# Taking a group's attention outputs out of PSUM ahead of the next maxima on VectorE

### What does this kernel compute?

```python
# block 0, 8 heads of 40: the main attention, and a small one whose keys and values are x itself
hs = _mha(x @ Wq, enc @ Wk, enc @ Wv)              # 512 queries, 1020 keys
ca_hs1 = _mha(ca_q1, x, x)                         # 192 distinct queries, 512 keys
ca_hs2 = _mha(ca_hs1 @ Wq, ca @ Wk_ca, ca @ Wv_ca) # 4 keys
x = (hs + ca_hs2) @ Wout + b_out + x
# block 1, 20 heads of 16: self-attention, cross-attention, gated feed-forward
h1 = _ln(x);  x = _attn(h1, h1, q1, k1, v1, o1) + x    # 512 queries, 512 keys
h2 = _ln(x);  x = _attn(h2, ctx, q2, k2, v2, o2) + x   # 512 queries, 1024 keys
h3 = _ln(x);  a, g = split(h3 @ ff_w1 + ff_b1);  x = a * gelu(g) @ ff_w2 + ff_b2 + x
```

### Which lines change?

Where a step carries the first part of the normalisation (the transposition out of PSUM), VectorE now does it as the first thing in the step. Before, it came after the step's first item, and so also after `part_maxima`, where a group's maxima ended in that step. The other three parts stay where they were. A step without chunks of maxima is the same as before. The change stands in `maxima` within `dve_attention`, so that it holds for all four attentions.

```diff
         def maxima(chunks, normalising=None):
 
+            if normalising is not None and normalising[1] == 0:
+                normalise(*normalising)
+                normalising = None
             for c in chunks:
                 ended, items = st.chunk(c)
                 if ended is not None:
```

### Where does the old version spend its time?

How to read it: one execution, slowest core, us unless ns; L and a number is a source line. 1 busy time by engine, 2 the same in 40 slices (tenths; PEclk the granted TensorE clock), 3 DMA queues, 4 the chain that set the end, 5 groups by cost and what they waited for, 6 DMA issues and landing times.

```text
span 958.1 us, 11352 instructions
## 1 busy us (share of the span) xinstructions
PE 861.1 (90%) x4148; PEld 470.2 (49%) x4148; DVE 624.0 (65%) x1178; ACT 470.4 (49%) x682; POOL 65.6 (7%) x87
## 2 busy tenths in 40 slices
PE   4669989999989999989988789999999998789998
PEld 3656744444456675333333544333333332468988
DVE  4244647777673637788774678999999981657141
ACT  4423444445542541555556503766766768456031
POOL 2200001300004021000000300000000000030000
PEclk9877999999997996788789865999999999879999
DMA  6938667532310073122107140222222000500000
GB/s 218 272 106 236 212 183 236 160 101 65 106 42 22 21 247 117 44 66 60 43 1 133 47 129 1 51 52 51 51 51 51 2 1 2 233 1 1 28 1 28
DMA packets 30966, 83.18 MB, mean 87 GB/s; under 512 B 5172, under 2 KB 9212, under 8 KB 28606
## 3 DMA queue, kind: packets, MB, share of 16 engines
q1 hardware_dynamic: 30110, 79.71, 29.2%
q0 software_dynamic: 800, 2.73, 1.0%
HBM read 56.12 MB, written 25.89 MB: 86 GB/s over the span
## 4 chain that ended last, share of the span: by engine, by line
PE 60%; DVE 25%; DMA 6%; ACT 4%; issue 3%; POOL 1%; SPq 1%; DVEq 0%; ACTq 0%; POOLq 0%
PE PS L858 17%; PE PS L801 12%; DVE maxp L960 11%; PE PS L1366 8%; PE PS L553 8%; PE PS L838 6%; DVE negm L960 4%; PE PS L1378 4%; PE PS L1190 3%; DVE turned L990 2%; DMA k_d<-split 2%; DMA ca_nat<-in_ca 2%; ACT probs L924 1%; DMA w_v<-in_Wv 1%; DVE out_t L1009 1%
## 5 line engine op out<-in xcount | busy, mean ns | idle before, releaser
L924 ACT ACTIVATE probs<-PS 128x1024 f32<-128x1024 f32 (+1 forms) x336 | 311.2, 971 | 166.2 <-PE PS L838 161.4
L960 DVE TENSOR_REDUCE maxp<-PS 128x1 f32<-128x512 f32 x448 | 281.2, 679 | 55.2 <-PE PS L801 54.1
L801 PE MATMUL PS<-k_sl,q_sl 48*128 48x512 f32 (+3 forms) x640 | 267.4, 502 | 21.7 <-DMA q_sl<-q_d 11.0
L801 PEld LDWEIGHTS PS<-k_sl,q_sl 48*128 48x128 f32 (+2 forms) x640 | 122.9, 206 | 203.5 <-DVE maxp L960 120.5
L838 PE MATMUL PS<-q_sl,k_sl 50*128 50x512 f32 (+3 forms) x672 | 208.1, 443 | 8.4 <-ACT probs L924 5.2
L960 DVE TENSOR_REDUCE negm<-PS 128x1 f32<-128x512 f32 (+1 forms) x192 | 122.5, 678 | 44.4 <-PE PS L801 43.9
L838 PEld LDWEIGHTS PS<-q_sl,k_sl 50*128 50x128 f32 (+2 forms) x672 | 104.3, 196 | 56.1 <-ACT probs L924 23.8
L858 PE MATMUL PS<-probs,v2c 128*32 128x512 f32 x640 | 86.6, 610 | 5.8 <-DVE turned L990 5.8
L591 DVE TENSOR_TENSOR split<-PS,split 128x512 fp32r<-128x512 f32 (+3 forms) x54 | 34.7, 650 | 49.2 <-ACT split L568 49.1
L858 PE MATMUL PS<-probs,v0c 128*64 128x512 f32 (+1 forms) x256 | 62.9, 612 | 1.5 <-DVE turned L990 0.7
L858 PE MATMUL PS<-probs,v1c 128*32 128x512 f32 x320 | 51.0, 709 | 9.7 <-DVE turned L990 9.7
(11 more groups left out here) (178 smaller groups left out, 979.6 us busy)
## 6 DMA issues: line engine op xcount, KB each, us to landing
k_d<-split SPq DMA_DIRECT2D x20, 512.0 KB, 3.4
q_d<-split SPq DMA_DIRECT2D x12, 512.0 KB, 3.1
k_sl<-k_d SPq DMA_DIRECT2D x8, 640.0 KB
k_sl<-k_d SPq DMA_DIRECT2D x40, 128.0 KB
q_sl<-q_d SPq DMA_DIRECT2D x40, 128.0 KB
k_sl<-k_d SPq DMA_DIRECT2D x20, 256.0 KB
w_raw<-in_ff_w SPq DMA_DIRECT2D x1, 3840.0 KB, 11.8
k_d<-split SPq DMA_DIRECT2D x10, 256.0 KB, 3.7
```

Source lines behind the costliest of these rows:

```text
L801: nc.tensor.matmul(PS[0:a.qt, SBANKS[k % 3], 0:cn], q_view(g)[f:f + a.rows, j // a.stack, q * a.qt:(q + 1) * a.qt], k_view(g)[f:f + a.rows ...
L924: nc.scalar.activation(probs[0:a.size[t], x % PRING, :, 0:a.nq], PS[0:a.size[t], 2 * (x % 2):2 * (x % 2) + 2, 0:a.nq], ACT.Exp, scale=a.sc ...
L960: nc.vector.tensor_reduce((maxp if nch > 1 else negm)[0:a.qt, g.turn, o:o + 1], PS[0:a.qt, SBANKS[k % 3], 0:a.chunks[c][1]], AX.X, ALU.max ...
```

### What were the times without the change?

| what | value |
|---|---|
| time, median of 3 runs (lowest to highest) | 961.96 us (955.62 to 968.9) |
| the profiled execution's own time | 959.91 us |
| its span | 958.1 us |
| TensorE matmul busy | 861.1 us (90%) |
| VectorE busy | 624.0 us (65%) |
| ScalarE busy | 470.4 us (49%) |
| maxima on VectorE (L960), both forms | 281.2 + 122.5 us, 640 of them |
| transposition out of PSUM (L990) | 22.8 us, 36 of them |
| chain that ended last, by engine | PE 60%, DVE 25%, DMA 6%, ACT 4% |

### What was expected?

The prediction took TensorE's wait at group boundaries for VectorE's transposition as the bound; savings of 3.2 (cross), 4.9 (self) and 2.4 us (main and small), about 10 us, gave 952 us, between 944 and 961.

### Did it help?

The kernel now needs 2.9% less time.

The kernel takes 935.76 us after the change (median of 6 runs, 932.6 to 938.42) against 963.0 us before (6 runs, 955.62 to 968.9): a ratio of 0.9714, 95% interval 0.9665 to 0.9764, 27 us less. The profiled execution took 934.07 us, its span 932.3 us, and the mean granted clock of TensorE (the share of its full clock that it was given) rose from 0.916 to 0.934.

The account below looks back on a forecast made before the run.

Parts of the forecast that it names:

- the price of a self-attention boundary: Self-attention group boundary: TensorE stands still 1.14 us for the transposition; 0.7 us gained at each of 7, 4.9 us.
- the transposition has nothing new to wait for, and TensorE starts the values earlier: Group's first step: old values already precede the score tile; new values start about 0.6 us earlier, 1 us with casts.
- the cross, main and small attentions: Their group boundaries with maxima to come: 0.4 us at 8 of cross, 0.2 us at 12 of main and small.
- the 0.7 forecast: Gain in us per self-attention boundary, where VectorE has more room in the steps that follow; 7 boundaries, 4.9 us.
- the later maximum holding up the score banks: Counter-case: maximum 0.7 us later, TensorE waits for score banks; 27 boundaries 0.3 us longer each, 970 us; no separate chance.

### Why was the prediction wrong?

Main cause, stated outright: in the self-attention, TensorE's standstill of 1.14 us at a group boundary was followed by some 3 to 10 us at the lower granted clock, 0.50 instead of 1.00, at five of seven boundaries in the profiled execution. The change takes the standstill away, and the clock stays up. That is about 12 of the 16 us that the self-attention gained, and of the 25.8 us between the two profiled spans; the kernel as a whole went from 963.0 to 935.76 us, where 952 were forecast.

The step that failed is the price of a self-attention boundary. The prediction took TensorE's standstill as the whole of it, counted 0.7 us of that at each of 7 boundaries, 4.9 us in all, and put the clock at nothing without a reason; the profiles show 15.7 us, of which some 3.9 are the order and 11.8 the clock.

How the 12 come about: the times from one transposition out of PSUM to the next, in us, seven groups of the self-attention.

| kernel | 1 | 2 | 3 | 4 | 5 | 6 | 7 | sum | clock |
|---|---|---|---|---|---|---|---|---|---|
| before | 12.29 | 15.45 | 13.67 | 13.97 | 15.99 | 12.29 | 14.68 | 98.34 | 0.84 |
| old order, standstill filled with matmuls | 12.30 | 12.59 | 12.28 | 12.58 | 15.40 | 12.29 | 11.97 | 89.4 | 0.96 |
| after | 11.66 | 11.94 | 11.63 | 11.94 | 11.92 | 11.66 | 11.94 | 82.69 | 1.00 |

In the kernel before, the clock of the seven groups was 1.00, 0.78, 0.88, 0.88, 0.68, 1.00 and 0.77; the two at 1.00 are the two of 12.29 us. At full clock the old order takes 12.3 or 12.6 us, the new one 11.65 or 11.94. Between the last two rows, five groups differ by 0.63 to 0.65 us and the last by 0.03; with the fifth, where the clock fell, taken like the five, the order is worth 3.9 us in all. The other 11.8 of the 15.65 us from 98.34 to 82.69 are clock.

- **Right: the transposition has nothing new to wait for, and TensorE starts the values earlier.** The standstill ahead of the values, 0.72 us in the cross-attention and 1.14 in the self-attention, is down to 0.13 us or less at the boundaries that still have maxima: the value matmuls' wait for the transposition went from 19.5 to 1.4 us over the whole kernel.
- **Right, and about the size forecast: the cross, main and small attentions.** Forecast were 3.2 us for cross and 2.4 for main and small; the profiles show 3.4 and 2.7 us from the first to the last transposition. In the main attention the transposition itself now stands 2.06 us ahead of the values instead of 0.76; counted from the first values behind a transposition, the stream of these two attentions gained 4.0 us. The change made in these streams alone took 953.45 us against 961.94.
- **Right in kind, mis-sized by a missing term: the self-attention.** Of the 15.7 us measured, the direct gain at full clock, 0.64 us at a boundary, bears out the 0.7 forecast; the other 11.8 us are the lost clock, which the sum lacked. The granted clock of that stage was not read: it was 0.84, while the cross-attention, with a shorter standstill at the same place, ran at 1.00. It was there to be read in the profile before: in the self-attention eight value matmuls took 1.94 us in some steps and 1.06 in others.
- **Did not happen: the later maximum holding up the score banks.** TensorE's idle time ahead of the score tiles' matmuls is 22.7 us after against 21.7 before.

Three runs carry the cause. Filling the standstill with repeats of a score tile, in the old order and with the values no earlier behind the transposition, took 952.99 us against 961.94 for the old order as it was. Putting a standstill of 1.13 us back into the new order, with an unused maximum ahead of the transposition, gave 960.31 us against 935.76, with a mean granted clock of 0.890 to 0.912 in its ten runs against 0.927 to 0.936. And the old order with the casts alone moved behind the transposition, which shortens the standstill from 1.14 to 0.72 us, took 945.31 us, 16.6 us less than before, where the waits themselves are worth 3.

The Trainium skill, "TensorE: Matmul & The Clock Gate", section "A second HAM failure mode: psum-queue depth-cycling", tells of a kernel whose frequent small idle times between groups of matmuls made the clock go back and forth between its two levels. This trace agrees: slices of 2 us at 0.50 and at 1.00 within one group, after standstills of 1.14 us.

Not the change's doing are some 2.4 of the 25.8 us between the two profiled spans. The first transposition starts at 143.13 us before and at 139.13 after, 4.0 us earlier; 1.3 us of that is the transposition's own earlier place, as told above. But the first exponential of the first stream, ahead of which no group boundary lies, already starts at 122.76 us before and at 120.32 after. In the other four profiles it starts at 122.25 to 125.94 us.

What stays open: why that first part was faster in this one profile; its mean granted clock up to the first transposition was 0.94 against 0.89, but nothing was run on that. Nor was it settled what, besides the length of a standstill, decides whether the clock falls: in the self-attention one group of seven met the lower clock at a standstill of 0.22 us, and two of seven did not at 1.14 us.

### What carries over to other kernels?

Before pricing a wait of TensorE by its length, read the granted clock of that stage, and the duration of equal matmuls on both sides of the wait; where it is below 1.00, a wait of about 1 us can cost one to three times itself again in the steps behind it (1.4 to 3.4 us on a group of 12.3 or 12.6 us here). Then shortening such a wait is worth more than the chain of waits says, and the cheapest way may be to move the smallest instructions: here moving the cast of the maxima and its subtraction alone, which took 0.42 us off the standstill, was worth 16.6 us. Where another stage has a similar wait at full clock (0.72 us here), its gain is the wait at most (0.5 us at a boundary here), so the two are summed by different prices.

### What was not expected of the hardware?

The lower clock came after a standstill of 1.14 us in five of seven cases before, and after one of 0.72 us in none of the cross-attention's seven groups (clock 1.00 over 162.3 us). But in the self-attention one group of seven met it after 0.72 us and one at 0.22 us. And a longer standstill did not always bring it: at the eighth boundary of the self-attention, the one with no maxima left, TensorE stood still for 1.65 us in the profile before, and the clock stayed at 1.00 up to 538 us; of the four profiles with this standstill of 1.64 or 1.65 us, the lower clock followed in two. Useless work on TensorE paid: four repeats of a score tile at each of seven boundaries made the kernel 9 us shorter.
